# Key products, stores and pack loads of an attention, moved and split in a macaron layer on eight cores

**Profiler page.** One profiled execution on the slowest core, in us unless ns is written; L12 is line 12 of the kernel. 1 busy time (PEld: TensorE's weight loads), 2 busy tenths in 40 slices (PEclk: granted clock), 3 DMA queues, 4 the chain that ended last, 5 costly groups with the idle time before them and its releaser, 6 DMA issues.

```text
span 397.4 us, 7746 instructions; the slowest of 8 cores (395.4 to 397.4 us)
## 1 busy us (share of the span) xinstructions
PE 377.6 (95%) x2896; PEld 321.7 (81%) x2896; DVE 281.9 (71%) x629; ACT 181.9 (46%) x387; POOL 122.6 (31%) x171
## 2 busy tenths in 40 slices
PE   6899999999999999999999998499999999999996
PEld 5778889988998878988899886477777777776896
DVE  2789999795698966989745678455665656443785
ACT  1666654323243223432334446254665766863332
POOL 1489840221003134022200026003425433872320
PEclk9899999999999999999999999689999999999999
DMA  6911240070000100001405057940580002310000
GB/s 147 324 49 33 75 116 2 2 264 0 2 1 2 53 2 26 2 0 54 158 2 211 2 198 149 343 142 2 133 293 2 2 2 58 106 54 1 2 2 27
DMA packets 17654, 30.23 MB, mean 76 GB/s; under 512 B 2000, under 2 KB 9552, under 8 KB 17616
## 3 DMA queue, kind: packets, MB, share of 16 engines
q1 hardware_dynamic: 14752, 20.82, 16.9%
q10 hardware_dynamic: 2672, 8.39, 7.0%
q0 software_dynamic: 192, 0.52, 0.5%
HBM read 18.98 MB, written 10.75 MB: 75 GB/s over the span
## 4 chain that ended last, share of the span: by engine, by line
PE 80%; DVE 7%; DMA 5%; ACT 2%; SPq 2%; issue 2%; POOL 1%; DVEq 0%; ACTq 0%
PE front_ps L1832 7%; PE ffn_gate_ps L49 6%; PE ffn_gate_ps L51 6%; PE ffn_gate_ps L50 6%; PE ffn_out_ps L770 6%; PE ffn_out_ps L772 5%; PE ffn_out_ps L771 5%; PE front_ps L1867 5%; PE ffn_up_ps L49 4%; PE ffn_up_ps L51 4%; PE ffn_up_ps L50 4%; DMA k_stack<-wide_blocks 3%; PE max_ps L1790 2%; PE front_ps L1726 2%; PE ffn_mix_ps L747 2%
## 5 line engine op out<-in xcount | busy, mean ns | idle before, releaser
L869 ACT ACTIVATE ffn_tanh<-ffn_gate_ps 128x512 f32<-128x512 f32 x48 | 28.7, 598 | 108.1 <-PE ffn_gate_ps L51 107.4
L770 PE MATMUL ffn_out_ps<-block,ffn_hidden_hi 128*128 128x256 f32 x192 | 55.4, 288 | 0.0
L1122 DVE SCALAR_TENSOR_TENSOR ffn_gated<-ffn_tanh,ffn_gate_ps 128x512 f32<-128x512 f32 x48 | 32.8, 684 | 31.6 <-ACT ffn_tanh L869 31.6
L1945 ACT ACTIVATE probs<-front_ps 128x480 f32<-128x480 f32 (+1 forms) x96 | 46.6, 526 | 18.4 <-PE front_ps L1832 16.7
L772 PE MATMUL ffn_out_ps<-block,ffn_hidden_lo 128*128 128x256 f32 x192 | 53.5, 279 | 0.0
L771 PE MATMUL ffn_out_ps<-block,ffn_hidden_hi 128*128 128x256 f32 x192 | 53.5, 278 | 0.0
L2036 DVE TENSOR_REDUCE maxima<-max_ps 128x2 f32<-128x1024 f32 x32 | 38.6, 1222 | 14.8 <-PE max_ps L1780 14.4
L1113 DVE TENSOR_TENSOR ffn_hidden_lo<-ffn_hidden,ffn_hidden_hi 128x512 fp32r<-128x512 f32 x48 | 39.7, 827 | 0.1
L954 POOL TENSOR_TENSOR ffn_mix<-ffn_row_exp,ffn_expo 128x512 f32<-128x512 f32 x16 | 16.4, 1044 | 75.6 <-DVE ffn_row_exp L1088 75.5
L770 PEld LDWEIGHTS ffn_out_ps<-block,ffn_hidden_hi 128*128 128x128 f32 x192 | 36.0, 188 | 2.0 <-issue 1.0
L771 PEld LDWEIGHTS ffn_out_ps<-block,ffn_hidden_hi 128*128 128x128 f32 x192 | 36.2, 188 | 0.9
(11 more groups left out here) (348 smaller groups left out, 979.6 us busy)
## 6 DMA issues: line engine op xcount, KB each, us to landing
k_stack<-x_sb SPq DMA_DIRECT2D x12, 256.0 KB, 3.4
k_stack<-wide_blocks SPq DMA_DIRECT2D x12, 256.0 KB, 7.1
k_stack<-v_rows SPq DMA_DIRECT2D x4, 512.0 KB, 4.4
x<-x_sb SPq DMA_DIRECT2D x4, 512.0 KB, 3.0
wide_blocks<-k_stack SPq DMA_DIRECT2D x1, 2048.0 KB, 8.2
k_pack<-k_stack ACTq DMA_DIRECT2D x1, 2048.0 KB, 13.9
ffn_xhi<-k_stack ACTq DMA_DIRECT2D x1, 2048.0 KB, 11.7
ffn_xlo<-k_stack ACTq DMA_DIRECT2D x1, 2048.0 KB, 12.6
```

Source lines behind the costliest of these rows:

```text
L770: pe.matmul(out_tile(tt), x_hi, w_hi, start=False, stop=False)
L1122: v.scalar_tensor_tensor(out=gated[:, :], in0=tanh[:, u % 2, :], scalar=1.0, in1=gate_ps[:, u % 2, :], op0=ALU.add, op1=ALU.mult).then_inc ...
L1945: act.activation(probs[:, step % PROBS, j, 0:width, :], score_ps[:, n % RING, 0:width * QUERIES].rearrange("p (i q) -> p i q", i=width), A ...
```

**Starting point.**

| | us |
|---|---|
| median of 3 runs | 399.37 (399.03 to 399.98) |
| the profiled execution | 399.23 |
| its span on the slowest core | 397.4 |
| spans of the eight cores | 395.4 to 397.4 |
| TensorE busy in it | 377.6 (95%) |
| VectorE busy | 281.9 (71%) |
| ScalarE busy | 181.9 (46%) |
| GpSimd busy | 122.6 (31%) |

**Computes.**

```python
def layer(x):                                   # x: 2 x 1024 tokens, 256 features
    x = x + 0.5 * ffn(layernorm(x))             # routed experts + gated MLP
    x = x + attention(layernorm(x))             # 16 heads of 16, LoRA on q, k, v, o
    return x + 0.5 * ffn(layernorm(x))

def attention(x):
    q, k, v = (split(lora_linear(x, *w)) for w in (wq, wk, wv))
    scores = einsum('bhqd,bhkd->bhqk', q, k) * SCALE
    return lora_linear(merge(einsum('bhqk,bhkd->bhqd', softmax(scores), v)), *wo)
```

**Modification.** Key 5 moves from the front of the attention to the place of key 6, key 6 to the sixth step of the first pair of groups, key 7 to the fourth step of the second pair, and value rows 6 to the front, in the place of key 5. A key's high part is stored once, not twice, and a pack is loaded by four transfers, one for each of the four rows of a feature, each into every fourth partition. Pack 1 is loaded by SyncE's queue ahead of the stores of keys 4 to 7, not by ScalarE's; pack 2 behind the work beside the first step of its group. At the start of the kernel the first pair of tiles is normalized and turned before the statistics of the second two pairs, and ScalarE normalizes pair 1 and rounds the first gate weight ahead of the copy of the routing weights.

```diff
 def normalize_on_scalar(act, n, x_sb, q, tiles, batch):
     act.wait_ge(n.shift_done, batch)
-    act.wait_ge(n.turned, q - 1)
+    if q >= 2:
+        act.wait_ge(n.turned, q - 1)
...
-    WARM_BEFORE_FOLD = 18
+    WARM_BEFORE_FOLD = 23
...
         keep_warm(WARM_BEFORE_FOLD)
+        turn(0)
         pe.wait_ge(router_in, 32)
...
         fold.then_inc(folded, 1)
-        turn(0)
-        pe.wait_ge(fold_out, 1)
         for j in range(1, EARLY_PAIRS):
             turn(j)
+            if j == 1:
+                pe.wait_ge(fold_out, 1)
             rows_product(j - 1)
...
-            normalize_on_scalar(act, n, x_sb, q, tiles_of(q), 1 if q < EARLY_PAIRS else 2)
+            normalize_on_scalar(act, n, x_sb, q, tiles_of(q), q // 2 + 1 if q < EARLY_PAIRS else 3)
...
+        normalize(1)
+        weights.round_on_scalar(act, "gate0")
         act.wait_ge(folded, 1)
         act.activation(keep["route_w"][:, :, :, :, :].rearrange("p k t h y -> p (k t h y)"), gate_ps[:, 0, :],
                        ACT.Copy).then_inc(fold_out, 1)
         normalize(2)
-        weights.round_on_scalar(act, "gate0")
         high_parts(0)
         normalize(3)
+        high_parts(1)
         routes_out(0)
-        high_parts(1)
+        weights.round_on_scalar(act, "up0")
         high_parts(2)
-        weights.round_on_scalar(act, "up0")
         high_parts(3)
...
-        for quarter in range(2):
-            look_at_pairs(quarter)
+        look_at_pairs(0)
         normalize(0)
-        normalize(1)
-
+        shift_on_vector(v, n, lambda a: pairs_across(a, 0), 0)
+        look_at_pairs(1)
+        copy_full(0)
         shift_on_vector(v, n, lambda a: pairs_across(a, 1), 1)
-        copy_full(0)
         copy_full(1)
...
     def stage_free(self, engine, m):
         if m % PROJECTED >= 2:
-            engine.wait_ge(self.k_stored[m - 2], 48)
+            engine.wait_ge(self.k_stored[m - 2], 32)
...
-        for i, part in enumerate((hi, lo, hi)):
+        for i, part in enumerate((hi, lo)):
             engine.dma_start(stack[:, 1 + i, at], part).then_inc(self.k_stored[m], 16)
...
-                engine.wait_ge(self.k_stored[m], 48)
+                engine.wait_ge(self.k_stored[m], 32)
         engine.wait_ge(self.fill_stored, PACKS * 16)
-        rows = dram["k_stack"][b, f].rearrange("(s q) i x -> (q i) s x", s=SLOTS)
-        engine.dma_start(pack.bitcast(F32), rows).then_inc(self.k_in[p], 16)
+        rows = dram["k_stack"][b, f].rearrange("(s q) i x -> q i s x", s=SLOTS)
+        for i, source in enumerate((0, 1, 2, 1)):
+            engine.dma_start(pack.bitcast(F32)[i::COPIES, :, :], rows[:, source, :, :]).then_inc(self.k_in[p], 16)
...
 FRONT = [("mine_turn", 0), ("key", 4), ("rows", 4), ("query", 0), ("query", 1), ("rows", 5), ("query", 2),
-         ("query", 3), ("turn", 0), ("turn", 1), ("key", 5), ("max", 0)]
+         ("query", 3), ("turn", 0), ("turn", 1), ("rows", 6), ("max", 0)]
...
-                 ("turn", 1): ((0, 4),), ("key", 6): ((1, 0),), ("query", 4): ((1, 2),)}
+                 ("turn", 1): ((0, 4),), ("key", 5): ((1, 0),), ("query", 4): ((1, 2),)}
...
-BESIDE = {(0, 0): (("key", 6),), (0, 1): (("query", 4),), (0, 2): (("key", 7),), (0, 3): (("query", 5),),
-          (0, 5): (("rows", 6),), (1, 0): (("query", 6),), (1, 1): (("rows", 7),), (1, 2): (("query", 7),),
+BESIDE = {(0, 0): (("key", 5),), (0, 1): (("query", 4),), (0, 3): (("query", 5),), (0, 5): (("key", 6),),
+          (1, 0): (("query", 6),), (1, 1): (("rows", 7),), (1, 2): (("query", 7),), (1, 3): (("key", 7),),
...
         sp.dma_start(pair_numbers[:, :], dram["pair_numbers"].partition_broadcast(P)).then_inc(places_in, 16)
+        proj.load_pack(sp, dram, 1, k_packs[1])
         for m in range(PROJECTED, KEY_PRODUCTS):
             proj.store_key(sp, dram, m)
...
             if u == 0 and 2 * d % SLOTS == 0:
-                pe.wait_ge(proj.k_in[pack_of(2 * d)], 16)
+                pe.wait_ge(proj.k_in[pack_of(2 * d)], COPIES * 16)
...
                 if g == 0:
-                    pe.wait_ge(proj.lo_done, 6)
+                    pe.wait_ge(proj.rows_out, 7)
...
-                    normalize_on_scalar(act, norm, keep["x"], JT + 2 * LAST + q, (t, t + 1), 3)
+                    normalize_on_scalar(act, norm, keep["x"], JT + 2 * LAST + q, (t, t + 1), 4)
...
-            if (kind, i) == ("key", 5):
-                proj.load_pack(act, dram, 1, k_packs[1])
+            if (kind, i) == ("max", 0):
+                for m in range(2, PROJECTED):
+                    act.wait_ge(proj.k_stored[m], 32)
...
         for g in range(GROUPS):
-            if g == SECOND_PACKS_FROM:
-
-                act.wait_ge(proj.rows_done, TILES)
-                proj.load_pack(act, dram, 2, k_packs[2])
             if g == SECOND_PACKS_FROM + 1:
                 proj.load_pack(act, dram, 3, k_packs[3])
...
+                if (g, st) == (SECOND_PACKS_FROM, 0):
+
+                    act.wait_ge(proj.rows_done, TILES)
+                    proj.load_pack(act, dram, 2, k_packs[2])
                 exponential(g, st, 0)
                 exponential(g, st, 1)
```

**Effect.** Run time went up by 7.3%.

| | before | after |
|---|---|---|
| median, us | 399.49 (399.03 to 399.98) | 428.87 (427.50 to 430.19) |
| ratio | | 1.0735 [1.0673, 1.0796] |
| profiled execution | 399.23 | 430.19 |
| spans of the eight cores | 395.4 to 397.4 | 401.5 to 428.4 |
| mean granted clock of the cores | 0.983 to 0.987 | 0.904 to 0.970 |

The change costs 29 us. All cores are slower, and one or two far more than the others. Left out are two executions in which several cores of one die ran at a lower clock, as they did in two of the kernel before beside them (433.25 and 429.17 us): 446.63 us of the kernel with one transfer for a pack, and 444.34 us of the kernel with key 7 and rows 7 exchanged and packs issued by SyncE.

A forecast was written before the change was run, and what follows sets the result against it. The prediction took TensorE, running products in program order, as the bound, losing time only where a ring bank is not emptied. It summed -4.6 - 2.8 + 3 + 0.7 = -3.7 us, expecting 395.6 us, between 391.0 and 400.0.

The forecast's parts named there:

- ScalarE's wait of 5.23 us for a key's store at the front goes, and 4.6 us are gained: Front of the attention: key 5, its stage free, removes the wait; about 0.5 us stays for rounding, 4.6 us gained.
- Without that pause the clock gives 2.8 us more: Behind the front's pause: clock 0.80 over 14 us; if the rest ran at full clock, 2.8 us of lost cycles return.
- Key 7's store holds ScalarE some 3 us at group 4: Group 4: pack 3's load waits for key 7, stored about 10 us after its product begins; group 4 begins about 7 after.
- 3 us in all for the hold and the late pack: Groups 3 and 4: ScalarE's wait for key 7's store and pack 2 landing late together cost 3 us.
- The moved work at the start of the kernel costs 0.7 us: Kernel start: first gate weight rounded ahead of the routing copy, so the two later pairs follow it, costing 0.7 us.
- The other side: key 7's store competes with pack 2, ScalarE is held 8 us, the clock falls again, 402 us: Groups 3 and 4: strongest way to a slower result, key 7's store as long as contended stores before; slower overall given 0.16.

**Why the prediction was wrong.**

**The main cause.** The change puts short pauses of TensorE into groups 3 and 4 of the attention. Behind the first of them, of 1.0 to 1.1 us, the granted clock falls on all eight cores to its lower level (0.50, 1.2 of 2.4 GHz); in the profiled execution it stays there 14 to 20 us on seven cores and 61 us on the slowest, although TensorE is busy nearly all that time, and the slowest core sets the time. On that core the stretch from pack 3 to group 11 took 72.4 us in place of about 45.3, which is 27 of the 29 us lost. An estimate from the count of products (143 in 20 us at the lower clock, 227 on another core at full clock): these 61 us lose some 23 us, and a pause of 3.2 us is most of the rest.

**What makes the pauses** is three parts of the change, each of which was enough by itself:

- Four issues for a pack in place of one. They hold ScalarE 2.7 to 4.0 us by core, where one held it 0.37, and the exponentials come behind them in program order. In the kernel as changed the first fall of the clock stands behind pack 2's four issues on every core. With keys 6 and 7 made in the first pair of groups and ScalarE issuing both packs, TensorE paused once, for 1.6 us, and the kernel took 420.64 us (lowest 411.36). With the same keys and SyncE issuing the packs, it took 395.79 (highest 396.45). SyncE also begins 5 to 8 us earlier by core, but in the slower kernel TensorE waited for exponentials there and not for the pack.
- Key 7 made in group 3. ScalarE must wait for its store at group 4 before it may load pack 3. With key 7 moved there in the kernel before, and pack 2's load put behind it, ScalarE was held 6.0 to 8.7 us and TensorE 4.1 to 6.8 by core, no core waited for pack 2, and the time was 418.87 us; with the single stores and fourfold loads of the change undone and the rest kept, it was 411.0 and 413.49. With key 7 alone made two steps earlier in the kernel as changed, the time fell from 428.87 to 417.62 us.
- Pack 2 issued behind the product of group 3. It lands about 10 us after its issue, and some cores want it a little sooner. With the first two parts out, three cores waited for it: behind 1.1 us the clock stayed low for some 44 us (that core took 417.5 us), behind 2.2 us for some 7 (401.9), and behind 0.7 us it did not fall. The time was 406.91 to 424.32 us, while the seven cores other than the slowest were back at 394 to 402.

With all three out (keys 6 and 7 in the first pair of groups, SyncE issuing the packs; the single stores and fourfold loads stay), the kernel took 395.79 us against 398.57 for the kernel before beside it, ratio 0.9921 [0.9897, 0.9945], and the clock stayed at 1.00 there on all eight cores. So the fall does not come in this part of the attention whatever the places. Nor does the transfer of a pack alone make it fall: in the kernel with only the late pack left, the five cores that waited for no pack had the same transfers and kept the full clock.

**Step by step.** The prediction was 395.6 us, in 391.0 to 400.0.

- *ScalarE's wait of 5.23 us for a key's store at the front goes, and 4.6 us are gained.* The mechanism held: ScalarE's wait was 0.74 us and TensorE's pause 0.57 in place of 5.12.
- *Without that pause the clock gives 2.8 us more.* This failed on most cores. The clock fell at the front all the same on seven of eight cores, on the slowest behind pauses of 1.14, 0.57 and 0.47 us: from 256 to 270 us it was 0.55 there, where 0.80 was granted before, and 1.00 on one core. From the end of the first ffn to group 2, where ScalarE makes its second copy of `turned`, the mean core gained 2.5 us where 7.4 were forecast, although key 7's product had left this stretch. In the kernel with keys 6 and 7 early and SyncE's loads, key 7's product is back in it, the clock at the front stayed at 1.00 on five cores, and the mean core gained 4.3.
- *Key 7's store holds ScalarE some 3 us at group 4.* Right in size, 3.7 us on the slowest core, but by luck: it landed 13.5 us after the product began, where 10 were forecast, and ScalarE came to it after 9.7, where 7 were. And pack 3's four issues behind it, for which the prediction had no term, took 3.56 us, so that the exponentials were held 7.40 us in all.
- *3 us in all for the hold and the late pack.* Here the sum failed. It charged the pauses at their own length and left out what the clock does behind them. TensorE's two waits for exponentials on the slowest core are 4.2 us in all, near enough to 3; with the lower clock behind them the stretch lost 27 us on that core, some 23 of them to the clock by the estimate above. Its sign was in the trace before: behind the pause at the front, 0.80 of the clock was granted over 14 us. The prediction took that as a gain when a pause goes and did not charge it where it made new ones.
- *The moved work at the start of the kernel costs 0.7 us.* Not shown: the last store of the first ffn stands 0.5 us later (mean of the cores), but the cores lie 3.6 us apart there, and the start was not tried alone.
- *The other side: key 7's store competes with pack 2, ScalarE is held 8 us, the clock falls again, 402 us.* The nearest to what happened, with the wrong price. The store held ScalarE 3.7 us in the kernel as changed, and 7.40 only with the four issues; and the fall of the clock was priced at a few us.

The Trainium skill's page "DMA: Bandwidth & Descriptors", section "Issuing engines are not separate DMA queues", says that starting transfers from several engines saves only the sequencer time of starting them. The traces agree: by the pages of the slowest cores the transfers of a pack landed 5.3 to 9.7 us after ScalarE's issues and 7.6 to 11.8 after SyncE's, no sooner. The Trainium skill calls that time usually small beside the transfer; here it was some 3 us in order ahead of exponentials, and taking it off ScalarE, with the earlier begin that this allows, separates 395.79 from 420.64 us.

**What stays open.** Why most cores come back from the lower clock after 3 to 20 us and one or two stay there for 30 to 60, at the same busy share and behind the same pause; no run tells that apart. How the cost divides among the three parts in the kernel as changed is not known either, since each is enough to make the clock fall. Nor is the length of one pause all that counts: at the front seven cores of the kernel as changed and all eight of the one that took 395.79 us paused for 1.1 us, and on one and on five of them the clock stayed at 1.00.

**What to carry to other kernels.**

Where TensorE is nearly always busy, a new pause of a microsecond is not priced by its length: look at the granted clock behind the pauses that the trace already has, and charge at least that again for each new one, for the slowest of all cores. Here the trace before showed 7 to 10 us of the lower clock, and the worst core had 61. Count the issues on an engine that also computes: splitting a load in four multiplies the issue time, and an engine with nothing urgent in order behind it (here SyncE) can take it. A value that another engine waits for in order must be made early enough for product, store and load to land, or the place that it leaves free is paid for further on.

**What the runs showed of the hardware.**

- From 268 us to 330 us, over all cores of the ten executions profiled, the clock was at 0.50 within 4 us of every wait of TensorE of 0.93 us or longer that found it higher (the longest 7.4 us), and it did not fall behind any wait of 0.45 to 0.75 us. Elsewhere this did not hold: at the front the clock stayed at 1.00 behind 1.14 us on some cores, and in the kernel before behind 1.0 to 1.2 us at 20 us.
- The lower clock lasted from about 3 us to about 60 us with TensorE nearly always busy: on the slowest core of the kernel after from 289 to 350 us (TensorE busy 1.00 from 300 on), on another core of the same execution until about 299. A product bears it out: one of 64 by 512 elements took 748 ns (median) on the first core there, and 462 on the other at full clock. The Trainium skill's page "TensorE: Matmul & The Clock Gate", section "Seeing it yourself", reports a gate on trn2 that was seen stuck, at a quarter, for over 50 us; the length agrees with the 60 us here, the level here is a half.
- One issue of a whole pack on ScalarE's queue took 0.37 to 0.40 us; four issues, each into every fourth partition, took 2.5 to 4.0 us by core, and on SyncE's queue 2.5 to 3.7.
